# Model load and narrow attentions' setup rearranged in an eight-stage transformer kernel

## The edit

x is requested from ScalarE's queue inside the constants' block; the block of its own goes, and layer 0's setup waits for x at its end. The constants' block makes the masks four wide, and the narrow attentions' own copies go. In the setup, GpSimd clears one `qz`, VectorE one and ScalarE one; GpSimd then clears the `vb` buffers and writes their ones there, so the main block no longer does. In layer 0 the slopes are computed ahead of the weight splits, ScalarE instead of VectorE spreads them to rows, and the six `kz` row loads are issued ahead of the wait for the slopes. `vb` is allocated before the setup's staging buffers.

```diff
@@ narrow_attention
-    PRESETS = 2 + VB
+    PRESETS = 2
-        mask_q, mask_k = k.sb("mask_q", [P, 4, P], BF16), k.sb("mask_k", [P, 4, P], BF16)
+        vb = [k.sb(f"vb{b}", [P, 2, 16, 32]) for b in range(VB)]
...
                     if a.biased:
+                        for b in range(QZ):
+                            for r in range(2):
+                                sp.dma_start(kz[b][BODY + r:BODY + r + 1, :, :].bitcast(FP32),
+                                             c.aug_x[2:3, :].bitcast(FP32).unsqueeze(1).to_broadcast([1, NT, SEQ])).then_inc(rows_loaded, 16)
                         sp.wait_ge(slope_ready, 3)
                         sp.wait_ge(zeros, QZ)
                         for b in range(QZ):
                             sp.dma_start(qz[b][BODY:MAXED, :, :].bitcast(FP32), slope_rows[:, :, :].bitcast(FP32)).then_inc(rows_loaded, 16)
-                            for r in range(2):
-                                sp.dma_start(kz[b][BODY + r:BODY + r + 1, :, :].bitcast(FP32),
-                                             c.aug_x[2:3, :].bitcast(FP32).unsqueeze(1).to_broadcast([1, NT, SEQ])).then_inc(rows_loaded, 16)
-                            n += 3
+                        n += 3 * QZ
+                        sp.wait_ge(c.x_loaded, 16)
...
                 @block.gpsimd
                 def _(pool):
-                    for b in range(QZ):
-                        nc.gpsimd.memset(qz[b][:, :, :].bitcast(FP32), 0.0).then_inc(zeros, 1)
+                    nc.gpsimd.memset(qz[0][:, :, :].bitcast(FP32), 0.0).then_inc(zeros, 1)
+                    for b in range(VB):
+                        nc.gpsimd.memset(vb[b][:, :, :, :], 0.0).then_inc(v_zeros, 1)
+                    pool.wait_ge(v_zeros, VB)
+                    for b in range(VB):
+                        nc.gpsimd.memset(vb[b][:, :, :, D:D + 1], 1.0)
+
+                @block.scalar
+                def _(act):
+                    nc.scalar.activation(qz[2][:, :, :].rearrange("p h x -> p (h x)"), c.ident[:, 0:1].to_broadcast([P, 16 * SEQ]),
+                                         ACT.Copy, scale=0.0).then_inc(zeros, 1)
+                    if a.biased:
+                        act.wait_ge(slope_ready, 2)
+                        nc.scalar.activation(slope_rows[:, :, :], slope[:, :].bitcast(FP32).unsqueeze(2).to_broadcast([2, 16, SEQ]),
+                                             ACT.Copy).then_inc(slope_ready, 1)
 
                 @block.vector
                 def _(dve):
-                    for half in range(2):
-                        nc.vector.tensor_copy(mask_q[:, 2 * half:2 * half + 2, :], c.mask_q[:, :, :])
-                        nc.vector.tensor_copy(mask_k[:, 2 * half:2 * half + 2, :], c.mask_k[:, :, :])
+                    nc.vector.memset(qz[1][:, :, :].bitcast(FP32), 0.0).then_inc(zeros, 1)
                     dve.wait_ge(loaded, 16 * len(sources))
...
...
         @block.gpsimd
         def _(pool):
-            for b in range(VB):
-                nc.gpsimd.memset(vb[b][:, :, :, :], 0.0).then_inc(zeros, 1)
-            pool.wait_ge(zeros, VB)
-            for b in range(VB):
-                nc.gpsimd.memset(vb[b][:, :, :, D:D + 1], 1.0).then_inc(presets, 1)
-
@@ Constants
-        self.mask_q = k.sb("mask_q", [P, 2, P], BF16)
-        self.mask_k = k.sb("mask_k", [P, 2, P], BF16)
+        self.mask_q = k.sb("mask_q", [P, 4, P], BF16)
+        self.mask_k = k.sb("mask_k", [P, 4, P], BF16)
...
+                @block.scalar
+                def _(act):
+                    nc.scalar.dma_start(x[:, :], dram["x"]).then_inc(self.x_loaded, 16)
+
...
-                    for b in range(2):
+                    for b in range(4):
                         nc.vector.tensor_copy(self.mask_q[:, b, :], mq[:, :])
                         nc.vector.tensor_copy(self.mask_k[:, b, :], mk[:, :])
@@ program
-        with nc.Block() as block:
-            @block.sync
-            def _(sp):
-                sp.dma_start(x[:, :], d["x"]).then_inc(x_loaded, 16)
-                sp.wait_ge(x_loaded, 16)
```

More of the change, by code:

```diff
@@ L293, in score @@
                     nc.tensor.matmul(banks[hh].rearrange("p (b t) -> p b t", t=HALF)[:, 0:4:2, :], c.ident_b[:, :],
-                                     c.mask_q[:, :, :], start=True, stop=True, skip_group_check=True)
+                                     c.mask_q[:, 0:2, :], start=True, stop=True, skip_group_check=True)
                 for qb in range(2):
@@ L1514, in narrow_attention @@
             sq_, sk_, sv_ = ks.sb("q", [P, 16, PAD]), ks.sb("k", [P, 16, PAD]), ks.sb("v", [P, VD])
-            loaded, wo_loaded, high_ready, zeros, rows_loaded = (
-                ks.sem(n) for n in ("loaded", "wo_loaded", "high_ready", "zeros", "rows_loaded"))
+            loaded, wo_loaded, high_ready, zeros, v_zeros, rows_loaded = (
+                ks.sem(n) for n in ("loaded", "wo_loaded", "high_ready", "zeros", "v_zeros", "rows_loaded"))
             sources = [(sq_[:, :, :], w["wq"].rearrange("p (h r) -> p h r", h=16)),
@@ L1558, in _ @@
                 def _(pool):
-                    for b in range(QZ):
-                        nc.gpsimd.memset(qz[b][:, :, :].bitcast(FP32), 0.0).then_inc(zeros, 1)
+                    nc.gpsimd.memset(qz[0][:, :, :].bitcast(FP32), 0.0).then_inc(zeros, 1)
[12 more added lines that the diff above has]
+                                             ACT.Copy).then_inc(slope_ready, 1)
                 @block.vector
                 def _(dve):
-                    for half in range(2):
-                        nc.vector.tensor_copy(mask_q[:, 2 * half:2 * half + 2, :], c.mask_q[:, :, :])
-                        nc.vector.tensor_copy(mask_k[:, 2 * half:2 * half + 2, :], c.mask_k[:, :, :])
+                    nc.vector.memset(qz[1][:, :, :].bitcast(FP32), 0.0).then_inc(zeros, 1)
                     dve.wait_ge(loaded, 16 * len(sources))
+                    if a.biased:
+                        raw_v = raw[:, :].rearrange("p (h r) -> p h r", h=16)[:, :, 26]
+                        nc.vector.tensor_scalar(slope_high[:, :], raw_v, c.aug_low[0:2, 0:1], None,
+                                                ALU.mult).then_inc(slope_ready, 1)
+                        dve.wait_ge(slope_ready, 1)
+                        nc.vector.tensor_tensor(slope[:, :], raw_v, slope_high[:, :].bitcast(FP32),
+                                                ALU.subtract).then_inc(slope_ready, 1)
+                        dve.wait_ge(slope_ready, 2)
                     n = 0
@@ L1577, in _ @@
                     if a.biased:
[L1578 to L1586, removed]
                         dve.wait_ge(bias_summed, 1)
@@ L1600, in narrow_attention @@
         pt = [k.sb(f"pt{b}", [P, 3, 4, P]) for b in range(PT)]
-        vb = [k.sb(f"vb{b}", [P, 2, 16, 32]) for b in range(VB)]
         o_raw = [k.sb(f"o_raw{b}", [P, 4, SEQ]) for b in range(2)]
@@ L1620, in narrow_attention @@
         misc = [k.bank(f"misc{b}") for b in range(2)]
-        (zeros, presets, xs_high, xs_ready, qk_done, high_ready, low_ready, v_done, v_ready, qk_stored, qk_loaded, near_done,
+        (presets, xs_high, xs_ready, qk_done, high_ready, low_ready, v_done, v_ready, qk_stored, qk_loaded, near_done,
          causal_ready, far_done, near_top, far_top, tops_done, mz_ready, mz_loaded, st_done, exp_ready, pv_done, o_ready,
          sums_loaded, inv_ready, inv_stored, oc_loaded, inv_loaded, on_ready, y_done, y_ready) = (k.sem(n) for n in (
-             "zeros", "presets", "xs_high", "xs_ready", "qk_done", "high_ready", "low_ready", "v_done", "v_ready", "qk_stored",
+             "presets", "xs_high", "xs_ready", "qk_done", "high_ready", "low_ready", "v_done", "v_ready", "qk_stored",
              "qk_loaded", "near_done",
@@ L1672, in scores_t @@
                 if masked:
-                    nc.tensor.matmul(bank[:, :], c.ident_b[:, :], mask_k[:, :, :], start=True, stop=True,
+                    nc.tensor.matmul(bank[:, :], c.ident_b[:, :], c.mask_k[:, :, :], start=True, stop=True,
                                      skip_group_check=True)
@@ L1686, in scores_near @@
                 hold(pe, near_top, n)
-                nc.tensor.matmul(s_near[:, :], c.ident_b[:, :], mask_q[:, :, :], start=True, stop=True,
+                nc.tensor.matmul(s_near[:, :], c.ident_b[:, :], c.mask_q[:, :, :], start=True, stop=True,
                                  skip_group_check=True)
@@ L1699, in scores_far @@
                     nc.tensor.matmul(s_far[:, b * BANK:(b + 1) * BANK].rearrange("p (h t) -> p h t", h=2)[:, :, P:SEQ],
-                                     c.ident_b[:, :], mask_q[:, 0:2, :], start=True, stop=True, skip_group_check=True)
+                                     c.ident_b[:, :], c.mask_q[:, 0:2, :], start=True, stop=True, skip_group_check=True)
                 for h in range(4):
@@ L2056, with __init__ @@
 class Constants:
-    def __init__(self, nc, stack, dram):
+    def __init__(self, nc, stack, dram, x):
```

(14 more changed lines are left out.)

## The program it belongs to

```python
# layer 0: biased projections, ALiBi slopes, causal
q, k, v = (heads(x @ W.T + b) for W, b in ((Wq, bq), (Wk, bk), (Wv, bv)))
scores = q @ k.T / sqrt(8) + where(i >= j, -slope[h] * abs(i - j), -inf)
x = layernorm(x + merge(softmax(scores) @ v) @ Wo.T + bo)
# layer 2: no biases, head size 16, plain causal mask
scores = q @ k.T / sqrt(8) + where(i >= j, 0, -inf)
x = layernorm(x + merge(softmax(scores) @ v) @ Wo)
```

## Baseline

| quantity | value |
|---|---|
| time, median of 3 | 4530.69 us (4524.01 to 4533.95) |
| the profiled execution's own time | 4541.93 us |
| its span in the profile | 4540.2 us |
| mean granted TensorE clock | 0.952 |
| PE busy | 4084.7 us (90%) |
| DVE busy | 2459.8 us (54%) |
| ACT busy | 2453.4 us (54%) |
| POOL busy | 1245.3 us (27%) |
| DMA, mean rate over the span | 42 GB/s |

### One profiled run, no edit

How to read it: one execution, slowest core, us unless ns; L and a number is a source line. 1 busy time by engine, 2 the same in 40 slices (tenths; PEclk the granted TensorE clock), 3 DMA queues, 4 the chain that set the end, 5 groups by cost and what they waited for, 6 DMA issues and landing times. The chain is left out here.

```text
span 4540.2 us, 84342 instructions
## 1 busy us (share of the span) xinstructions
PE 4084.7 (90%) x30046; PEld 3082.2 (68%) x30046; DVE 2459.8 (54%) x4069; ACT 2453.4 (54%) x5381; POOL 1245.3 (27%) x1311
## 2 busy tenths in 40 slices
PE   4999976999999999876899985999979999999977
PEld 3666643777777777543677773788848888888844
DVE  4666554444444444434465554545435776767655
ACT  2555544666666666644354544554544555555544
POOL 2222300343334333201233330000004455554400
PEclk9999987999999999988899997999988999999989
DMA  3444300000000000000677771000000000000000
GB/s 111 124 120 126 100 5 28 1 2 1 1 2 1 2 1 1 1 10 21 167 185 172 177 181 43 1 1 1 1 21 1 2 2 1 2 2 1 1 6 37
DMA packets 200326, 188.81 MB, mean 42 GB/s; under 512 B 37529, under 2 KB 196840, under 8 KB 199162
## 3 DMA queue, kind: packets, MB, share of 16 engines
q1 hardware_dynamic: 196864, 182.53, 15.6%
q10 hardware_dynamic: 3072, 1.05, 0.1%
HBM read 104.71 MB, written 63.96 MB: 37 GB/s over the span
## 5 line engine op out<-in xcount | busy, mean ns | idle before, releaser
L352 ACT ACTIVATE l1a_probs<-l1a_scores,l1a_top 128x128 f32<-128x128 f32 (+1 forms) x1024 | 423.9, 428 | 6.0 <-DVE l1a_top L395 6.0
L1804 ACT ACTIVATE l2a_pt<-l2a_s_t 128x512 f32<-128x512 f32 x384 | 229.1, 602 | 279.0 <-PE l2a_s_t L1677 278.8
L445 POOL TENSOR_TENSOR l1a_probs<-l1a_probs,l1a_inv 128x256 f32<-128x256 f32 x256 | 157.3, 614 | 690.3 <-DVE l1a_inv L401 690.3
L1804 ACT ACTIVATE l0a_pt<-l0a_s_t 128x512 f32<-128x512 f32 x384 | 229.8, 601 | 210.1 <-PE l0a_s_t L1677 208.7
L344 ACT ACTIVATE l1a_qk<-l1a_b_p 128x512 f32<-128x512 f32 x256 | 153.0, 598 | 304.6 <-PE l1a_b_p L265 304.6
L1451 POOL TENSOR_TENSOR l3a_raw<-l3a_raw,l3a_rms 128x1024 f32<-128x1024 f32 x64 | 184.8, 2906 | 391.0 <-DVE l3a_rms L1334 391.0
L1961 POOL TENSOR_SCALAR_AFFINE_SELECT l2a_pt<-l2a_pt 128x512 f32<-128x512 f32 x256 | 163.3, 638 | 377.6 <-ACT l2a_pt L1804 377.6
L447 POOL TENSOR_TENSOR l1a_probs<-l1a_probs,l1a_inv 128x512 f32<-128x512 f32 x256 | 266.6, 1041 | 0.0
L1446 POOL TENSOR_TENSOR l3a_sq<-l3a_raw 128x1024 f32<-128x1024 f32 x128 | 239.7, 1892 | 6.3 <-ACT l3a_raw L1259 6.3
L298 PE MATMUL l1a_scores<-l1a_qk 64*128 64x128 f32 (+1 forms) x2048 | 237.8, 351 | 0.0
L313 PE MATMUL l1a_b_o<-l1a_probs_t,l1a_vb 128*64 128x256 f32 (+1 forms) x2048 | 222.9, 338 | 2.6 <-DVE l1a_ot L411 2.6
(11 more groups left out here) (332 smaller groups left out, 10836.5 us busy)
## 6 DMA issues: line engine op xcount, KB each, us to landing
l2a_dqk<-l2a_qk SPq DMA_DIRECT2D x64, 512.0 KB, 4.0
l2a_qz<-l2a_dqk SPq DMA_DIRECT2D x192, 128.0 KB, 3.6
l2a_kz<-l2a_dqk SPq DMA_DIRECT2D x96, 256.0 KB, 4.4
l0a_qz<-l0a_dq SPq DMA_DIRECT2D x128, 96.0 KB
l0a_kz<-l0a_dk SPq DMA_DIRECT2D x32, 384.0 KB
l0a_dq<-l0a_qk SPq DMA_DIRECT2D x32, 256.0 KB, 2.4
l0a_dk<-l0a_qk SPq DMA_DIRECT2D x32, 256.0 KB, 2.7
l2a_o_c<-l2a_o_raw SPq DMA_DIRECT2D x128, 64.0 KB, 2.5
```

The costliest lines, as they stand in the source:

```text
L352: last = nc.scalar.activation(probs[n % KEPT][:, hh, cols], scores[n % 2][:, hh * BANK + cols.start:hh * BANK + cols.stop], ACT.Exp, bias= ...
L445: nc.gpsimd.tensor_tensor(kept[:, :, 0:HALF], kept[:, :, 0:HALF], scale[:, 0, :].unsqueeze(2).to_broadcast([P, 2, HALF]), ALU.mult)
L1804: nc.scalar.activation(pt[m % PT][:, u, :, :], s_t[n % 2][:, :].rearrange("p (h t) -> p h t", h=4), ACT.Exp, scale=a.scale).then_inc(exp_r ...
```

## Forecast, written ahead of the run

The prediction took the openings, where TensorE idles until the first attention's inputs are in place, as the bound, not arithmetic. Its terms, 6 + 8.5 + 4 + 8 = 26.5 us saved, gave 4504 us, range 4491 to 4517.

## Timing with the edit

About level: a run takes 0.45% less time than it did.

The changed kernel takes 4507.81 us (median; 4496.7 to 4536.11), the kernel before 4529.36 us, over 20 runs each; the ratio is 0.9955 with a 95% interval of 0.9939 to 0.9971, which is 20.4 us less (13 to 28). The profiled execution took 4513.28 us, with a span of 4511.5 us and a mean granted clock of 0.953.

The account below looks back on a forecast made before the run.

Parts of the forecast that it names:

- x beside the constants: Opening of the kernel: x's 12.7 us load moves beside the constants, so the first setup starts earlier; 6 us taken.
- constants unhurt: Opening: the constants still arrive at 4.90 us despite x's load, and the setup starts some 12 us earlier.
- constants queued behind x: Opening: the constants' small transfers queue behind x's 4 MB on the same engines; the setup starts only about 3 us earlier.
- The first setup block: Layer 0's setup, 22.6 us before: shared clearing, no mask copies and earlier kz loads save 8.5 us.
- The part up to the slope rows' loads: First setup, until the first late kz loads are issued: 15.4 us before, estimated at 10.5 us.
- The tail: First setup, after the first late kz loads are issued: 7.2 us before, estimated at 3.6 us.
- V's clearing and ones out of the main block: First attention's main block, before the first split of x: V's presets leave it, saving about 4 us.
- The second attention: Second narrow attention, opening to its split, 17.6 us before: less clearing and no V presets save 8 us together.
- The half for V's clearing: Second narrow attention's opening: V's presets go, saving 4 us.
- the half for the setup: Second narrow attention's opening: about 4 us of the 10.70 us of clearing goes.
- The risk named, a lower granted clock: TensorE, whole kernel: shifted buffers and earlier start cost a hundredth of its clock, some 41 us, giving 4545; slower 0.02.

## Afterwards

### Why the prediction was right, and three of its terms were too large

The main cause of the gain is that both narrow attentions begin earlier because their setups are rearranged: with the setups alone, x's load left where it was, the kernel took 0.9955 of the time before (0.9936 to 0.9974), the ratio of the whole change, and its openings were 16.9 us shorter of the whole change's 19.9 (in layer 0 up to the first near score, the first use of the reloaded queries; in layer 2 from the setup's start to the first split of x). x's early request alone shortened them by 3.2 us. 4504 us was predicted and 4507.81 measured. The mechanism held; the sum of 26.5 us was too large, against 19.9 us in the timelines and 20.4 us in the times. The interval of the times, 13 to 28 us, holds both sums, so only the timelines show what was too large.

- **x beside the constants, 6 us: the term came out at half.** The prediction named two cases, constants unhurt (12 us) and constants queued behind x (3 us), and took 6 between them. It was the second: the constants were ready at 14.12 us instead of 4.90, and the setup started 2.9 us earlier. The constants were ready only after x had landed, 12.6 us after its request at 0.80. That x's transfer holds them is shown by moving it: with x requested behind the weights, they were ready at 5.04 us. The Trainium skill, page "DMA: Bandwidth & Descriptors", section "Queues, rings and completion order", has each DMA engine serve its queues in turn and switch only between whole packets, each several descriptors long. The trace agrees that being on another queue did not help the constants; it does not show the turns themselves.
- **The first setup block, 8.5 us: 5.9 measured.** The part up to the slope rows' loads was sized well (10.5 us estimated, 10.4 measured), though 1.9 us of it are the queue's: the slope rows were ready at 24.76 us and waited until 26.70 for the `kz` loads now issued ahead of them. The tail, from there to the block's end, was not sized well: 3.6 us estimated, 6.3 measured (26.70 to 33.02). The estimate took the time the queue needed to issue the late `kz` loads off the tail of before, but moving issues ahead does not move the landing of the slope rows, for which the queue then waited 3.5 us. So the setup of layer 0 now ends by DMA issue and landing, not by clearing: with GpSimd clearing all three query buffers again, the first split came only 0.6 us later.
- **V's clearing and ones out of the main block, 4 us: 3.7 measured** (4.04 us between the block's start and the split before, 0.34 after). Put back, they cost 3.8 us there and 3.0 us in the second attention.
- **The second attention, 8 us: 6.6 measured** (17.6 to 11.0 us from the setup's start to the split). Here the clearing did set the end: done by GpSimd alone, the opening took 16.2 us. The half for V's clearing came out at 3.7 us, the half for the setup at 2.9 instead of 4 (13.5 us before, 10.7 after). With the clearing shared, something else ends later: GpSimd and VectorE are done by 2115.7 us, the queue, done issuing at 2113.6, still waits 2.1 us for loads to land, and the block ends at 2117.3. So the two halves overlap; with V's clearing moved back alone, the setup took 9.9 us, and 3.0 us were lost, not 4.
- **Left out of the sum: ScalarE's table load**, 1.28 us, which before stood between the first projection and its rounding, and now passes while ScalarE would idle in the setup. From the split to the first near score took 14.8 us instead of 15.6. With these 0.8 us the measured terms, 2.9, 5.9, 3.7 and 6.6, make up the 19.9 us.
- **The risk named, a lower granted clock, did not come true**: 0.953 in the profiled execution against 0.952, and on average 0.955 in 20 runs of the changed kernel against 0.953 in 19 of the kernel before.

The two profiled executions differ by more than the openings, 28.7 us. The excess of 8.8 us comes from the first attention's main block, 487.5 us before and 476.0 after, with a clock of 0.74 and 1.00 from 65 to 85 us; the other stages together took some 2.7 us more. It follows no part of the change: with x's early request alone, and a start only 3 us earlier than before, the block took 474.3 us at a clock of 1.00 in that stretch; with the setups alone and a start 10 us earlier, 481.5 us at 0.66; with the whole change but V's clearing, 485.9 us at 0.67. One pair of profiles would have overstated the gain by some 40%. Each kernel has one profile, so whether the change makes such stretches rarer is not shown.

What stays open: the totals do not separate the parts. With shared clearing undone, or V's move undone, the openings lose 5.7 us and 6.5 us of the 19.9, yet the ratios to before, 0.9954 and 0.9952, are the whole change's, with intervals of 8 us to either side. The second of them leaves the loss just outside. What part of the totals is the clock, 0.955 against 0.953 on average, is open too: that mean also counts stretches in which TensorE idles (0.50 from 2120 to 2147 us in the profile before, with nothing on TensorE). The split of the gain among the setup's parts is read from timelines, not from times.

### What to carry to other kernels

Read a setup block for what ends last, and follow that one engine: sharing the clearing paid 5.2 us where clearing ended last and 0.6 us where the DMA queue did. A large load started beside small ones that everything waits for can hold them for most of its own length (here 9.2 us of 12.6): requested 5.8 us earlier, it brought the setup only 2.9 us forward. Put behind the weights instead, it held the slope rows, for which the queue then waited 8.9 us against 3.5, and still the first score came 3.1 us sooner than with the change. An issue moved ahead on a queue delays what stands behind it: here the slope rows were ready 1.9 us before they could go. When a change is worth half a per cent, compare landmarks of the timelines near the change, since one pair of spans also holds the clock's own variation.

### What the runs showed of the hardware

0.27 MB of constants, ready at 4.90 us alone, were ready at 14.12 us with a 4 MB load on another engine's queue, and at 5.04 us with that load moved behind them.

VectorE's cast of a weight tile waits out GpSimd's clearing. The same cast, by tile, in the kernel before, where it started while GpSimd cleared, and in the kernel with x's request alone, where it started after (min, median, max ns; start us):

```profile
L1572 DVE CAST l2a_wq<-l2a_s_q x1: 3673/3673/3673, 2136.3 to 2136.3; 128x256 fp32r<-128x256 f32 x1
```

```profile
L1574 DVE CAST l2a_wq<-l2a_s_q x1: 274/274/274, 2121.6 to 2121.6; 128x256 fp32r<-128x256 f32 x1
```

It takes 3673 ns in the one and 274 ns in the other, while VectorE's own clearing took 3.47 us beside GpSimd's in both attentions of the changed kernel, though it started 0.93 us into GpSimd's in the one and 1.30 us in the other. The Trainium skill, page "SBUF — State Buffer", section "SBUF: two separate sides", tells of a port pair that GpSimd and some of VectorE's operations hold exclusively for a whole instruction. The trace agrees: the cast ends with GpSimd's clearing, and the clearing by VectorE is not held up.

TensorE was granted half speed for some 10 us in the first 90 us of some of the profiled executions, one of each kernel, and not of others, at the same work in the attention: from 76 to 86 us the windows of the kernel before show 0.50 of full speed, 1.2 of 2.4 GHz, with TensorE busy for 9.90 of those 10 us and 3.59 of the 5 us ahead of them (second number, PE busy; PEclk the third from the end):

```profile
66.00:71.00 5.00, 4.88 (x24) 4.36 (x22) 3.39 (x5) 0.00 (x0) 0.73 (x1) 1.00 0.30 85
71.00:76.00 5.00, 3.59 (x24) 3.33 (x24) 2.88 (x5) 0.95 (x3) 0.00 (x0) 0.85 0.35 122
76.00:81.00 5.00, 4.90 (x20) 3.57 (x20) 2.81 (x4) 1.47 (x3) 0.29 (x1) 0.50 0.43 126
81.00:86.00 5.00, 5.00 (x19) 3.84 (x19) 1.99 (x3) 1.68 (x3) 1.09 (x2) 0.50 0.30 76
86.00:91.00 5.00, 5.00 (x40) 3.75 (x39) 2.35 (x4) 2.42 (x6) 1.27 (x2) 0.79 0.00 0
```

What makes it fall in one profiled execution and not in another, no run here shows.
